# The attention sums of the first sample: eight one-column passes on TensorE, or four transposes and a VectorE sum

## The chip, the cores and the metric

The kernel runs on the 8 cores of one Trainium2 chip. Each core takes 4 of the 32 samples and nothing is exchanged between cores. The time is that of the slowest core in device microseconds, a median of several runs. The profile comes from one execution and shows the slowest core of it (core 3) unless another is named.

## The reference

Two graph layers, each with a residual, on `x` of 32 x 256 x 512 (B x C x N):

```python
h = jnp.maximum(_layernorm(x, axis=-1), 0.0)
# layer 0, with wm = adj
q = jnp.einsum('c,bcn->bn', wq, h)
k = jnp.einsum('c,bcn->bn', wk, h)
scores = q[:, None, :] + k[:, :, None]
scores = jnp.where(scores > 0, scores, 0.01 * scores)
att = jax.nn.softmax(scores, axis=-1)
agg = jnp.einsum('bcn,bmn->bcm', h, att)
x = x + jax.nn.relu(jnp.einsum('oc,bcm->bom', wm, agg) + bm[None, :, None])
...
# layer 1: h again from the new x; z_l, z_g, v = h times three weights; two
# 256 x 256 kernels per sample from the Gram matrices of z_l and z_g, masked by
# adj, each row divided by its sum, mixed by a gate; x = x + (K v) W_O
```

What matters here is the softmax of layer 0: the attention weights are formed without their divisor, and each column of messages is then multiplied by the inverse of the sum of the weights over n. The kernel computes these 512 sums per sample.

## The kernel before

Each core works through its B = 4 samples in TURNS = 6 turns of a software pipeline. In turn t, stage a (layer 0) handles sample t, stage b (the Gram part of layer 1) handles sample t - 1 and stage k (the last product) sample t - 2. Turn 0 has only stage a, and beside it the preparation of the weights. The order on each engine is written out by hand: one block of code for each engine (SyncE L337, GpSimd from L379, ScalarE from L460, VectorE from L691, TensorE from L1103), with semaphores between them. Every queue runs its instructions in the order of the code. Every fp32 product is split into a high and a low part, so that each product is three passes: `*_hi` is ScalarE's copy to the narrower format, `*_lo` VectorE's subtraction (`low_part`, L244). All transposes of TensorE are recorded with line L1105 (`turned`).

Stage a of one sample, as far as the change touches it:

- VectorE forms `att` (four tiles of 128 x 512, L923), and `attention_sum` adds the four to `att_sum` [128, 512] (L932 to L936; the second addition uses `inv_sum` as `pair_sum`). The sum over the 128 partitions is still open.
- TensorE's `sum_attention` (L1244) does it. In turns 1 to 3 it transposes the four 128 x 128 parts of `att_sum` into bank 3 of PSUM, and VectorE's `invert_sums` (L938) then sums each over its free axis (`reduce_sum`, L944) to `sum_cols` [128, 4]. In turn 0 four products with `ones_col`, a column of ones, give the 4 columns directly in bank 3 (L1253; an unsplit fp32 product is recorded as two passes, so eight).
- VectorE takes the reciprocal `inv_cols` (L948). TensorE waits for it and `spread` (four transposes of a column repeated 128 times, L1113) writes the inverse sums as rows to bank 3. ScalarE copies these to `inv_sum` (L642).
- VectorE's `scale_messages` (L901, L903) multiplies the two message tiles in PSUM by `inv_sum`. ScalarE adds the bias and applies relu (L662), VectorE adds the residual (L1026) and takes the statistics (L699, L704). `var2` (L1038) goes to GpSimd, which makes `rstd2` by a power (`inverse_deviation`, L391). VectorE makes `shift2` (L1045) and normalises one tile (L1048), ScalarE the other (L672). TensorE then transposes both in `turn_nodes` (L1105) for turn 1.

TensorE's order in turn 0 around the sums: `high_messages(0, 0)`, `(0, 1)`, `(1, 0)` (L1264, L1265), `sum_attention()`, `high_messages(1, 1)`, `low_messages(0, 0)` (L1273), the wait for `inv_cols_made` and the spread, `low_messages(0, 1)`, `(1, 0)`, `(1, 1)`, then the fold of two weights (L1123, L1132, L1134, whose last part waits for VectorE's `fold_low(2)`), `next_features_high` (L1299, L1301, which wait for sample 1's `h1_hi`), `turn_nodes(0)`, `next_features_low` (L1309). The `low_messages(1, ...)` wait for the second half of `att_lo`.

VectorE's order in turn 0: `attention()`, `features_low(1)`, `attention_sum()`, `attention_low(0)`, `invert_sums()`, `attention_low(1)` (both `att_lo`, L244), `norm_stats(1)` (L699, L704 for sample 1), the wait for `inv_sum_made`, `scale_messages(0)`, `scale_messages(1)`, `fold_low(2, (0,))` (L244, recorded as `z_lo`), the residual and statistics of sample 0 with `fold_low(2, (1,))` between, then `var2`, `shift2` and the normalising.

GpSimd in turn 0: the constants (L380 to L384), `fold_low(3)` (L418), then behind `att_split[1]` (the second `att_lo`) `weight_low_first(0)` (`w_lo`, L425), `norm_terms(1)` (L398, L391, L400, L403) for sample 1, and `rstd2` (L391). ScalarE in turn 0, behind the copy to `inv_sum`: relu of the messages (L662), one weight copy (L484), `first_norm(1)` (four passes, L471), which waits for `shift1` of GpSimd, then `fold_move((1,))` (L564) and the normalising of tile 1 (L672).

Of the kernel before, what the change touches and what calls it, by code (L numbers as in the profile page):

```python
# [18 lines left out]
P = 128  # L19
# [5 lines left out]
AX_X = mybir.AxisListType.X  # L25
# [6 lines left out]
def program(nc, x, adj, adj_t, small_in, w_lang_t, w_grav_t, w_fold, out):  # L32
# [4 lines left out]
    DT = D // P  # L37
    assert C == 2 * P and D == 4 * P and B % 2 == 0 and B >= 4

    with ExitStack() as ctx:  # L40
        def sb(name, shape, dt=F32):
            return ctx.enter_context(nc.sbuf_tensor(name, shape, dt))
# [5 lines left out]
            return [sem(f"{name}_{k}") for k in range(n)]  # L48

        ident = sb("ident", [P, P])  # L50
        ones_col = sb("ones_col", [P, 1])[:]
        minus_half = sb("minus_half", [P, 4])
        adj_off = sb("adj_off", [P, CT, C])
        adj_t_hi = sb("adj_t_hi", [P, CT, C + 2], F32R)
# [41 lines left out]
        att_sum = sb("att_sum", [P, D])  # L96
        sum_cols = sb("sum_cols", [P, DT])
        inv_cols = sb("inv_cols", [P, DT])
# [26 lines left out]
        bank = ctx.enter_context(nc.psum_tensor("bank", [P, 8, 512], F32))  # L125
# [15 lines left out]
        consts_made = sem("consts_made")  # L141
# [51 lines left out]
        sum_cols_ready = sem("sum_cols_ready")  # L193
        sum_cols_made = sem("sum_cols_made")
        inv_cols_made = sem("inv_cols_made")
# [182 lines left out]
        @block.gpsimd  # L378
        def _(pool):  # L379
            nc.gpsimd.memset(ident[:], 0.0).then_inc(ident_made, 1)  # L380
            nc.gpsimd.memset(ones_col, 1.0).then_inc(consts_made, 1)
            nc.gpsimd.memset(minus_half[:], -0.5).then_inc(consts_made, 1)
            pool.wait_ge(ident_made, 1)
            nc.gpsimd.affine_select(out=ident[:], in_=ident[:], compare_op=ALU.not_equal, fill=1.0, base=0,  # L384
                                    pattern=[[-1, P]], channel_multiplier=1).then_inc(ident_made, 1)
            pool.wait_ge(consts_made, 2)

            def inverse_deviation(var, rstd, var_made, rstd_made, count):

# [38 lines left out]
            for t in range(TURNS):  # L428
                has_k, has_b, has_a, has_n = which(t)
                a, b, k = t, t - 1, t - 2  # L430
                n, a_count, b_count = t + 1, t + 1, t
# [28 lines left out]
        def _(act):  # L460
# [24 lines left out]
                                     ACT.Copy).then_inc(w_hi_made[k][part], 1)  # L485


            act.wait_ge(consts_made, 2)
            nc.scalar.activation(att_c[:], minus_half[:], ACT.Exp)
            act.wait_ge(small_loaded, 16)  # L490
            nc.scalar.activation(adj_t_hi[:, :, C:C + 2], wqk, ACT.Copy).then_inc(adj_hi_made, 1)
# [21 lines left out]
            for t in range(TURNS):  # L513
                has_k, has_b, has_a, has_n = which(t)
                a, b, k, n = t, t - 1, t - 2, t + 1
                k_count, b_count, a_count, n_count = t - 1, t, t + 1, t + 2
# [178 lines left out]
        def _(dve):  # L695
# [102 lines left out]
            for t in range(TURNS):  # L798
                has_k, has_b, has_a, has_n = which(t)
                a, b, k, n = t, t - 1, t - 2, t + 1  # L800
                k_count, b_count, a_count = t - 1, t, t + 1
# [65 lines left out]
                if has_k:  # L867

                    dve.wait_ge(deg_mixed, k_count)
                    for ct in range(CT):  # L870
                        last = nc.vector.tensor_scalar(grav[:, ct, :], grav[:, ct, :], deg[:, 2 + ct:3 + ct], None,
                                                       ALU.mult)
# [9 lines left out]
                if has_k:  # L882
                    dve.wait_ge(grav_scaled, k_count)
                    for ct in range(CT):
                        last = nc.vector.scalar_tensor_tensor(
                            out=lang[:, ct, :], in0=lang[:, ct, :], scalar=deg[:, ct:ct + 1], in1=grav[:, ct, :],
                            op0=ALU.mult, op1=ALU.add)
# [49 lines left out]

                def invert_sums():  # L938

                    if a == 0:  # L940
                        dve.wait_ge(sum_cols_ready, 1)
                    else:
                        dve.wait_ge(sum_cols_ready, a_count)
                        nc.vector.reduce_sum(sum_cols[:], bank[:, 3, :].rearrange("p (n m) -> p n m", n=DT),  # L944
                                             AX_X).then_inc(sum_cols_made, 1)
                        dve.wait_ge(sum_cols_made, max(a, 2 * a - 2))
                    if a < 2:
                        nc.vector.reciprocal(inv_cols[:], bank[:, 3, 0:DT] if a == 0 else sum_cols[:]).then_inc(  # L948
                            inv_cols_made, 1)
                        return  # L950
                    nc.vector.reciprocal(inv_cols[:], sum_cols[:]).then_inc(sum_cols_made, 1)
                    dve.wait_ge(sum_cols_made, 2 * a - 1)
                    nc.vector.tensor_copy(wide, inv_cols[:].unsqueeze(1).to_broadcast([P, P // DT, DT])).then_inc(
                        inv_cols_made, 1)

# [50 lines left out]
                if has_a:  # L1006
# [40 lines left out]
                    for ct in range(1 if t == 0 else CT):  # L1047
                        last = nc.vector.tensor_scalar(normed2[:, ct, :], x2[:, a % 2, ct, :], mv2[:, ct, 0:1],  # L1048
                                                       rstd2[:, ct:ct + 1], ALU.subtract, ALU.mult)
# [53 lines left out]
        def _(pe):  # L1103
            def turned(dst, src, done=None):
                last = nc.tensor.transpose(dst, src, ident[:])  # L1105
                if done is not None:
                    last.then_inc(done, 1)
# [78 lines left out]
                                   normed2[:, ct, d * P:(d + 1) * P], ht_ready[h] if s == ct == 1 else None)  # L1186

            pe.wait_ge(ident_made, 2)
            pe.wait_ge(consts_made, 2)

            for _ in range(WARM_UP):
                turned(bank[:, 7, 0:P], ident[:])
# [4 lines left out]
            for t in range(TURNS):  # L1197
# [46 lines left out]
                def sum_attention():  # L1244

                    pe.wait_ge(att_summed, 3 * a_count)
                    if a > 0:
                        for n in range(DT):
                            turned(bank[:, 3, n * P:(n + 1) * P], att_sum[:, n * P:(n + 1) * P],
                                   sum_cols_ready if n == DT - 1 else None)  # L1250
                        return
                    for n in range(DT):
                        last = nc.tensor.matmul(bank[:, 3, n:n + 1], att_sum[:, n * P:(n + 1) * P], ones_col,  # L1253
                                                start=True, stop=True)
                    last.then_inc(sum_cols_ready, 1)

                def high_messages(pair, ct):

# [312 lines left out]
```

## Time and profile before

| | us |
|---|---|
| median of 3 runs | 170.31 |
| lowest and highest | 169.21, 170.86 |
| the profiled execution, its own time | 170.56 |
| its span on the slowest core (3) | 168.5 |
| spans of cores 0 to 7 | 166.8, 166.5, 166.7, 168.5, 166.1, 168.2, 167.2, 166.0 |

The span runs from the first to the last instruction of a core; the profiled execution's own time is 2.06 us more. Engines are named PE (TensorE's products), PEld (TensorE's weight loads, which overlap them), DVE (VectorE), ACT (ScalarE), POOL (GpSimd), SPq (SyncE's queue). Times in rows are us from the start of the span.

### The profile page before, as it was taken

To read this page: it belongs to the slowest core of one execution; us is meant where nothing else is said; L and a number is where in the kernel's file an instruction comes from. 1 tells how busy PE (TensorE), PEld (TensorE's weight loads), DVE (VectorE), ACT (ScalarE), POOL (GpSimd) and SP (SyncE) were. 2 spreads that over 40 slices of the span, in tenths; PEclk is the share of its full clock that TensorE was granted. 3 is DMA by queue.
4 is the path that set the end of the run, shared out by engine and by line. 5 is a ranking of instruction groups with operands and counts; after the bars stand their busy time and mean duration, and the time that the engine had idled before them with its cause. 6 is when DMAs were issued, how large, how long until landed. Compare 5 with 4: busy or idle time off the path is not lost.

```text
span 168.5 us, 2884 instructions; the slowest of 8 cores (166.0 to 168.5 us)
## 1 busy us (share of the span) xinstructions
PE 161.3 (96%) x1081; PEld 146.2 (87%) x1081; DVE 141.9 (84%) x371; ACT 85.5 (51%) x149; POOL 22.3 (13%) x40
## 2 busy tenths in 40 slices
PE   6999999999999999999999999999999999999970
PEld 6998788899989989999889899998898999987660
DVE  0799999699999999999998989979999894159960
ACT  3388829778993525464925135625061546423200
POOL 1303263160030040011000400000004000020000
PEclk9999999999999999999999999999999999999998
DMA  5899501900000030000020000000020000000052
GB/s 125 269 318 282 182 12 24 257 32 6 0 0 4 3 122 0 0 4 2 0 106 22 0 0 0 4 0 0 9 118 4 0 0 4 0 0 0 0 204 49
DMA packets 3325, 9.10 MB, mean 54 GB/s; under 512 B 496, under 2 KB 752, under 8 KB 3312
## 3 DMA queue, kind: packets, MB, share of 16 engines
q1 hardware_dynamic: 3168, 8.91, 17.0%
q8 instruction: 9, 0.15, 0.4%
q14 instruction: 4, 0.03, 0.1%
q10 hardware_dynamic: 144, 0.00, 0.0%
HBM read 6.82 MB, written 2.10 MB: 53 GB/s over the span
## 4 chain that ended last, share of the span: by engine, by line
PE 87%; DVE 8%; issue 1%; POOL 1%; ACT 0%; POOLq 0%; DVEq 0%
PE bank L249 15%; PE bank L251 15%; PE bank L250 15%; PE bank L1105 13%; PE bank L1264 5%; PE bank L1231 5%; PE bank L1230 5%; PE bank L1265 4%; PE bank L1273 4%; PE bank L1288 2%; PE bank L1123 1%; DVE stats L699 1%; PE bank L1132 1%; PE bank L1134 1%; DVE msg L903 1%
## 5 line engine op out<-in xcount | busy, mean ns | idle before, releaser
L249 PE MATMUL bank<-ht_hi,w_lo 128*128 128x256 f32 x120 | 33.9, 282 | 0.0
L251 PE MATMUL bank<-ht_hi,w_hi 128*128 128x256 f32 x120 | 33.3, 277 | 0.0
L250 PE MATMUL bank<-ht_lo,w_hi 128*128 128x256 f32 x120 | 33.3, 277 | 0.0
L249 PEld LDWEIGHTS bank<-ht_hi,w_lo 128*128 128x128 f32 x120 | 22.6, 189 | 0.1
L250 PEld LDWEIGHTS bank<-ht_lo,w_hi 128*128 128x128 f32 x120 | 22.5, 188 | 0.1
L251 PEld LDWEIGHTS bank<-ht_hi,w_hi 128*128 128x128 f32 x120 | 22.5, 188 | 0.0
L531 ACT ACTIVATE z_hi<-bank 128x512 fp32r<-128x512 f32 x16 | 9.4, 589 | 12.0 <-PE bank L251 12.0
L1231 PE MATMUL bank<-z_half,z_hi 128*128 128x256 f32 x64 | 15.5, 283 | 0.0
L1230 PE MATMUL bank<-z_hi,z_lo 128*128 128x256 f32 x64 | 15.5, 283 | 0.0
L391 POOL TENSOR_TENSOR rstd<-var,minus_half 128x2 f32<-128x2 f32 x7 | 5.8, 822 | 62.2 <-DVE var L1038 61.9
L244 DVE TENSOR_TENSOR z_lo<-bank,z_hi 128x512 fp32r<-128x512 f32 x16 | 11.0, 685 | 3.2 <-ACT z_hi L531 2.9
L249 PE MATMUL bank<-wvo_hi,ht_lo 128*128 128x512 f32 x32 | 13.5, 423 | 0.0
L1264 PE MATMUL bank<-att_hi,ah_lo 128*128 128x512 f32 x32 | 12.9, 405 | 0.1
L251 PE MATMUL bank<-wvo_hi,ht_hi 128*128 128x512 f32 x32 | 12.6, 394 | 0.0
L1265 PE MATMUL bank<-att_hi,ah_hi 128*128 128x512 f32 x32 | 12.5, 392 | 0.0
L250 PE MATMUL bank<-wvo_lo,ht_hi 128*128 128x512 f32 x32 | 12.5, 390 | 0.0
L1231 PEld LDWEIGHTS bank<-z_half,z_hi 128*128 128x128 f32 x64 | 12.2, 191 | 0.1
L1230 PEld LDWEIGHTS bank<-z_hi,z_lo 128*128 128x128 f32 x64 | 12.2, 191 | 0.1
L606 ACT ACTIVATE att_hi<-att 128x1024 fp32r<-128x1024 f32 x8 | 8.1, 1054 | 5.9 <-DVE att L923 5.9
L502 ACT ACTIVATE u_hi<-bank 128x512 fp32r<-128x512 f32 x6 | 3.6, 601 | 14.7 <-PE bank L251 14.7
L539 ACT ACTIVATE z_half<-z_hi 128x512 fp32r<-128x512 f32 x16 | 10.1, 634 | 0.5
L557 ACT ACTIVATE y_gram<-bank 128x512 f32<-128x512 f32 x8 | 4.8, 597 | 9.9 <-PE bank L1231 9.7
(201 smaller groups left out, 416.4 us busy)
## 6 DMA issues: line engine op xcount, KB each, us to landing
xs<-in_x SPq DMA_DIRECT2D x3, 512.0 KB, 6.1
y_gram<-in_w_fold SPq DMA_DIRECT2D x2, 512.0 KB, 7.0
y_gram<-in_w_lang_t SPq DMA_DIRECT2D x2, 512.0 KB, 4.9
out_x<-x SPq DMA_DIRECT2D x2, 512.0 KB, 2.8
out_x<-x SPq DMA_DIRECT2D x3, 256.0 KB, 2.6
xs<-in_x SPq DMA_DIRECT2D x2, 256.0 KB, 4.0
lang_grav<-in_w_fold SPq DMA_DIRECT2D x1, 512.0 KB, 9.0
x<-in_w_fold SPq DMA_DIRECT2D x1, 512.0 KB, 10.1
```

What stands on the lines that cost most here:

```text
L244: nc.vector.tensor_tensor(lo, full, hi.bitcast(F32), ALU.subtract).then_inc(done, 1)
L249: nc.tensor.matmul(dst, lhs_lo, rhs_hi, start=(begins and n == 0), stop=False)
L250: nc.tensor.matmul(dst, lhs_hi, rhs_lo, start=False, stop=False)
L251: last = nc.tensor.matmul(dst, lhs_hi, rhs_hi, start=False, stop=(ends and n == len(pairs) - 1))
L531: nc.scalar.activation(z_hi[:, w, 2 * h:2 * h + 2, :], bank[:, 4 + 2 * w + h, :].rearrange("p (t c) -> p t c", t=2), ACT.Copy).then_inc(z_ ...
L539: nc.scalar.activation(z_half[:, w, rows, :], z_hi[:, w, rows, :].bitcast(F32), ACT.Copy, scale=0.5).then_inc(z_half_made[w][h], 1)
L606: nc.scalar.activation(att_hi[:, 2 * h:2 * h + 2, :], att[:, 2 * h:2 * h + 2, :], ACT.Copy).then_inc(att_hi_made[h], 1)
L1105: last = nc.tensor.transpose(dst, src, ident[:])
L1230: nc.tensor.matmul(dst, z_lo[:, w, e, nodes], z_hi[:, w, e, :], start=n == 0, stop=False)
L1231: last = nc.tensor.matmul(dst, z_hi[:, w, e, nodes], z_half[:, w, e, :], start=False, stop=n == DT - 1)
L1264: nc.tensor.matmul(dst, ah_lo[:, n, outs], att_hi[:, n, :], start=n == 0, stop=False)
L1265: nc.tensor.matmul(dst, ah_hi[:, n, outs], att_hi[:, n, :], start=False, stop=False)
```

## The change

In turn 0 too, `sum_attention` transposes the four parts of `att_sum` and `invert_sums` sums them on VectorE; the column of ones, its memset and its count in `consts_made` go, and the counts of `sum_cols_made` rise by one.

```diff
-        ones_col = sb("ones_col", [P, 1])[:]
...
-            nc.gpsimd.memset(ones_col, 1.0).then_inc(consts_made, 1)
             nc.gpsimd.memset(minus_half[:], -0.5).then_inc(consts_made, 1)
...
-            pool.wait_ge(consts_made, 2)
+            pool.wait_ge(consts_made, 1)
...
-            act.wait_ge(consts_made, 2)
+            act.wait_ge(consts_made, 1)
...
                 def invert_sums():
 
-                    if a == 0:
-                        dve.wait_ge(sum_cols_ready, 1)
-                    else:
-                        dve.wait_ge(sum_cols_ready, a_count)
-                        nc.vector.reduce_sum(sum_cols[:], bank[:, 3, :].rearrange("p (n m) -> p n m", n=DT),
-                                             AX_X).then_inc(sum_cols_made, 1)
-                        dve.wait_ge(sum_cols_made, max(a, 2 * a - 2))
+                    dve.wait_ge(sum_cols_ready, a_count)
+                    nc.vector.reduce_sum(sum_cols[:], bank[:, 3, :].rearrange("p (n m) -> p n m", n=DT),
+                                         AX_X).then_inc(sum_cols_made, 1)
+                    dve.wait_ge(sum_cols_made, max(a_count, 2 * a - 1))
                     if a < 2:
-                        nc.vector.reciprocal(inv_cols[:], bank[:, 3, 0:DT] if a == 0 else sum_cols[:]).then_inc(
-                            inv_cols_made, 1)
+                        nc.vector.reciprocal(inv_cols[:], sum_cols[:]).then_inc(inv_cols_made, 1)
                         return
                     nc.vector.reciprocal(inv_cols[:], sum_cols[:]).then_inc(sum_cols_made, 1)
-                    dve.wait_ge(sum_cols_made, 2 * a - 1)
+                    dve.wait_ge(sum_cols_made, 2 * a)
...
-            pe.wait_ge(consts_made, 2)
+            pe.wait_ge(consts_made, 1)
...
                 def sum_attention():
 
                     pe.wait_ge(att_summed, 3 * a_count)
-                    if a > 0:
-                        for n in range(DT):
-                            turned(bank[:, 3, n * P:(n + 1) * P], att_sum[:, n * P:(n + 1) * P],
-                                   sum_cols_ready if n == DT - 1 else None)
-                        return
                     for n in range(DT):
-                        last = nc.tensor.matmul(bank[:, 3, n:n + 1], att_sum[:, n * P:(n + 1) * P], ones_col,
-                                                start=True, stop=True)
-                    last.then_inc(sum_cols_ready, 1)
+                        turned(bank[:, 3, n * P:(n + 1) * P], att_sum[:, n * P:(n + 1) * P],
+                               sum_cols_ready if n == DT - 1 else None)
```

## Rows read from the trace of the kernel before

**Rows 1.** The page: shares of the span in the chain that ended last, by engine.

```profile
PE 87%; DVE 8%; issue 1%; POOL 1%; ACT 0%; POOLq 0%; DVEq 0%
```

**Rows 2.** The chain in order of time: start us, length us, what.

```profile
29.80 0.71 POOL rstd L391
30.74 0.83 ACT att L672
31.61 1.09 PE bank L1105 x8
```

**Rows 3.** Waits of TensorE's weight loads, whole span: us in total, times, longest.

```profile
PEld bank L1105 <- DVE lang_grav L885: 0.7, 2, 0.5
PEld bank L1264 <- issue: 0.5, 1, 0.5
...
PEld bank L1105 <- issue: 0.4, 1, 0.4
PEld bank L1105 <- ACT att L672: 0.3, 1, 0.3
```

**Rows 4.** Timeline of TensorE's weight loads, turn 0: start, length, what, idle before.

```profile
20.07 0.97 PEld L1253 LDWEIGHTS bank<-ones_col,att_sum 128*128 128x128 f32 x8 [0.20 <-DVE att_sum L936]
20.96 0.19 PEld L1264 LDWEIGHTS bank<-att_hi,ah_lo 128*128 128x128 f32 x1
...
22.24 0.58 PEld L1105 LDWEIGHTS bank<-ident,inv_cols 128*128 128x128 f32 x4
22.79 1.23 PEld L1273 LDWEIGHTS bank<-att_lo,ah_hi 128*128 128x128 f32 x6
```

**Rows 5.** The same in turn 1.

```profile
47.70 0.59 PEld L1105 LDWEIGHTS bank<-ident,att_sum 128*128 128x128 f32 x4
48.26 0.19 PEld L1264 LDWEIGHTS bank<-att_hi,ah_lo 128*128 128x128 f32 x1
```

**Rows 6.** Timeline of VectorE, turn 0.

```profile
19.94 1.22 DVE L244 TENSOR_TENSOR att_lo<-att,att_hi 128x1024 fp32r<-128x1024 f32 x1
21.17 0.18 DVE L948 RECIPROCAL inv_cols<-bank 128x4 f32<-128x4 f32 x1
21.27 1.20 DVE L244 TENSOR_TENSOR att_lo<-att,att_hi 128x1024 fp32r<-128x1024 f32 x1
...
23.69 0.25 DVE L704 BATCH_NORM_AGGREGATE mv<-stats 128x2 f32<-128x6 f32 x2
24.10 1.29 DVE L903 TENSOR_TENSOR msg<-bank,inv_sum 128x512 f32<-128x512 f32 x2 [0.16 <-PE bank L1273]
```

**Rows 7.** Timeline of VectorE, turn 1.

```profile
48.16 1.22 DVE L244 TENSOR_TENSOR att_lo<-att,att_hi 128x1024 fp32r<-128x1024 f32 x1
49.29 0.69 DVE L944 TENSOR_REDUCE sum_cols<-bank 128x4 f32<-128x512 f32 x1
50.01 0.18 DVE L948 RECIPROCAL inv_cols<-sum_cols 128x4 f32<-128x4 f32 x1
50.10 1.19 DVE L244 TENSOR_TENSOR att_lo<-att,att_hi 128x1024 fp32r<-128x1024 f32 x1
```

**Rows 8.** Timeline of ScalarE, turn 0.

```profile
30.05 0.57 ACT L564 ACTIVATE msg<-bank 128x512 f32<-128x512 f32 x1
```

**Rows 9.** Timeline of GpSimd, turn 0.

```profile
22.54 2.40 POOL L425 TENSOR_TENSOR w_lo<-y_gram,w_hi 128x1024 fp32r<-128x1024 f32 x1 [4.51 <-DVE att_lo L244]
...
25.30 1.25 POOL L391 TENSOR_TENSOR rstd<-var,minus_half 128x2 f32<-128x2 f32 x1
```

**Rows 10.** The same of core 7.

```profile
25.29 0.70 POOL L391 TENSOR_TENSOR rstd<-var,minus_half 128x2 f32<-128x2 f32 x1
```

**Rows 11.** Windows: stretch, us, TensorE busy (instructions), granted clock, DMA share, GB/s.

```profile
1.60:8.40 6.80, 6.80 (x39) 1.00 0.85 241
8.40:31.60 23.20, 23.01 (x124) 1.00 0.57 175
...
164.00:168.50 4.50, 0.00 (x0) 0.87 0.28 64
```

## The prediction

> **What bounds the kernel now.** I read the views from the widest to the narrowest. The page comes first [rows 1]: the chain that ended last runs on TensorE for 87% of the span and on VectorE for 8%. So nearly every microsecond before the last stage is TensorE's, and a change counts only if it shortens TensorE's queue or makes it wait. The chain in order of time [rows 2] shows where the other engines have their say: from VectorE's `scale_messages` (L903, at 24.10 [rows 6]) to 31.61 us the chain is not TensorE's. It goes through VectorE (scaling, residual, statistics), GpSimd's power for `rstd2` (L391), ScalarE's normalising pass (L672), and back to TensorE with the eight transposes of `turn_nodes`. What TensorE does meanwhile, the fold of the weights and the next sample's first products, is filler: it ends 0.27 us too early, which the waits of its weight loads show as a wait for ScalarE's L672 [rows 3]. From there to the last stage that table has no wait of TensorE above 0.3 us at a time, since its 0.7 on VectorE and its 0.4 fall in the last stage, behind 150 us. So a delay of `turn_nodes` goes through to the end one for one, and a gain that TensorE makes before 31.34 us (31.61 less 0.27) is lost in the same wait. Turn 0's attention sum lies just ahead of that chain.
>
> **The change, part by part.**
>
> *The four sums on TensorE.* The eight one-column passes (four products, each recorded as two passes) start loading at 20.07, and the load after them starts at 20.96 [rows 4]: 0.89 us. Turn 1 already does the new thing: its four transposes start loading at 47.70, the next load at 48.26 [rows 5]: 0.56 us. Removed 0.89, added 0.56: TensorE is 0.33 us earlier. The pace when starting from a wait is perhaps 0.44 (the four loads of the spread, 22.24 to 22.79, take 0.55, so I keep 0.56). The transposes are thus done at about 20.8, well before VectorE wants them.
>
> *The sum and the reciprocal on VectorE.* Turn 1 has the whole sequence as it will be [rows 7]: from the start of `att_lo`'s first half to that of the reduction 1.13 us (48.16 to 49.29), to the reciprocal 0.72 (50.01), to the second half of `att_lo` 0.09 (50.10). Together 1.94. Turn 0 has 19.94, 21.17, 21.27 [rows 6]: 1.33. So VectorE gets 0.61 us later at the second `att_lo`: 21.88 in place of 21.27. This is less than the reduction's own 0.69, because today's reciprocal waits for the passes (it starts at 21.17, where the pace of turn 1 would allow 21.07), and that 0.1 goes. Bounds: 0.61 if the sums are there in time, 0.72 if the reduction waits as the reciprocal does.
>
> *What the first delay meets.* The reciprocal ends near 21.97 and today 21.35. TensorE would reach the spread of the inverse sums at 22.24 less 0.33 = 21.91, so it waits about 0.1 us and the spread comes no later than now. The next block, `low_messages(1, ...)`, waits for the second `att_lo`, which now ends at about 22.47 and will at 23.08; TensorE's third load behind the spread falls at about 23.15 (22.79 and two steps), so it is neither hurried nor held: a second place where the 0.33 is lost. Queued behind these waits are only the fold's products, which nothing waits for before the next turn.
>
> *What lies on the path.* VectorE's queue behind the second `att_lo` is the next sample's statistics, then `scale_messages`. The aggregates end at 23.94 now (23.69 + 0.25), and `scale_messages` starts at 24.10 [rows 6], having waited 0.16 for TensorE's messages. With 0.61 added the aggregates end at 24.55 and the messages are long there, so that wait goes: 24.10 becomes 24.55. The cost on the path is 0.61 - 0.16 = 0.45 us. From here every step hangs on the one before, through GpSimd's 0.71 at 29.80 to L672 at 30.74 [rows 2], so `shift2` and L672 are 0.45 later, and `turn_nodes` starts at 32.06.
>
> *ScalarE's queue.* L672 stands behind the fold's copy at 30.05 to 30.62 [rows 8], which stands behind the first normalising of sample 1, which waits for GpSimd, which waits for the second `att_lo` (`w_lo` at 22.54, [rows 9]). That chain gets 0.61 later as well. The copy would end at 31.23, and L672 may start at 30.74 + 0.45 = 31.19. So the two meet within 0.05 us. I take 0.45 for the path, with 0.5 as likely.
>
> *TensorE's next features.* Their second half needs ScalarE's second tile, also 0.6 later, so TensorE will stop there for a few tenths; it then has until 32.06, so this is part of the same wait, which grows from 0.27 to about 0.7 in sum.
>
> *The rest.* GpSimd loses one memset of 0.1 us in the first microsecond. The identity behind it may be some 0.03 us earlier, but the products after the warm-up wait for loads and ScalarE, so nothing. The counts that VectorE waits for in turns 1 to 3 rise by one, because turn 0 now adds one to `sum_cols_made`; the same instructions stand in the same order, so these cost nothing. No DMA and no queue's order is touched; the loads that wait for the fold's low parts start 0.45 us later and are needed in turn 1, 0.45 us later as well.
>
> *Sum.* Span 168.5 + 0.45 = 168.95 us on the slowest core; with the 2.06 us that lie around the span in the profiled execution (170.56 - 168.5) it is 171.01, which is 0.26% above its own 170.56. On the median of the runs, 170.31, it makes **170.8 us**.
>
> *A rule weighed.* The 39 warm-up transposes from 1.60 to 8.40 us, TensorE's only work there, run at a granted clock of 1.00, the level of 2.4 GHz [rows 11]. The Trainium skill (TensorE: Matmul & The Clock Gate, Part 4) says that transposes don't count as work for the clock in the way that products do, so it speaks against trading products for transposes. By the row the four cost what turn 1 shows; by the rule the clock could fall behind them, which is counted in the last rival.
>
> **The rivals.**
>
> *The forecast: VectorE's reduction shows, less its slack.* +0.45 us, 170.8. For it: the chain of rows, each link measured in this kernel, and a VectorE chain in which each step waits for the one before. Against: two queues meet within 0.05 us.
>
> *Faster: the reduction is hidden and TensorE's saving comes through.* This needs `turn_nodes` to be limited by TensorE's own queue. The gain would be the 0.33 us saved: 170.31 - 0.33 = 170.0. Against it stands the wait of 0.27 in rows 3: today TensorE already arrives too early, so to gain, the VectorE chain would have to become shorter although an instruction is added to it.
>
> *Slower: ScalarE's queue becomes the later one.* GpSimd's power for sample 1's deviation takes 1.25 us on this core and 0.70 on core 7 [rows 9, 10], with the same operands. The difference, 0.55, is a hold by VectorE, whose own fold subtraction starts at the same 25.30. If the shift makes such a hold come on top of the 0.61, ScalarE's copy ends at 30.62 + 0.61 + 0.55 = 31.78, and L672 starts about 1.04 later than 30.74 rather than 0.45. It decides from an added hold of 0.05 us. Time 170.31 + 1.04 = 171.35. For it: GpSimd's start moves by 0.61 and VectorE's subtraction by 0.45, so they no longer start together. Against it: VectorE will then be first, as on this core now, so the 1.25 already holds most of it. The Trainium skill (SBUF — State Buffer, SBUF: two separate sides) says that the port pair of the two engines is locked for a whole instruction, and that a VectorE instruction with two SBUF inputs holds off GpSimd's reads; the two durations agree with that.
>
> *Slower: the clock.* TensorE's waits around 31 us grow from 0.27 to about 0.7. If the granted clock fell to its lower level (1.2 GHz) behind them, the work up to the first copies of turn 1, some 3 us, would take twice as long: +3, 173.3. It decides from the first fall of the clock. In the rows the clock is below 1.00 only from 164 us on, where TensorE has no work at all; from 8.40 to 31.60 it is 1.00 [rows 11], although the wait of 0.5 us at turn 0's first messages (L1264) lies in there [rows 3].
>
> **How the numbers follow.** Forecast 0.72, faster 0.08, ScalarE's queue 0.15, clock 0.05. The first three all lie within 1% (1.7 us, about what a measurement can tell from no change), the last one above. The runs of before themselves spread from 169.21 to 170.86, so I add a little on both sides: faster 0.02, within 1% 0.93, slower 0.05. The range reaches from the faster rival less some spread, 169.7, to ScalarE's queue and some spread, 171.7.
>
> **What would show it.** Right: four loads of 0.14 us with `att_sum` in turn 0 and the next load 0.56 us after them; a reduction of 0.69 us at about 21.1 and the reciprocal at 21.8; `scale_messages` at 24.5 to 24.6 without a wait; `turn_nodes` at 32.0 to 32.1, with a wait before it on ScalarE; from there a constant offset of 0.45 to the end. Wrong: `scale_messages` still waiting for TensorE (the faster case), L672 starting right behind the copy and not behind `shift2` (ScalarE's queue), a granted clock under 1.00 between 20 and 40 us (the clock), or a distance that changes between turn 1 and the end, which would mean that TensorE is not what carries the delay.

## The result, and the profile after

| | before | after |
|---|---|---|
| median of 20 runs each, us | 169.97 | 170.77 |
| lowest and highest | 169.09, 170.86 | 170.41, 171.65 |
| profiled execution: its time, span of its slowest core | 170.56, 168.5 (core 3) | 170.74, 168.9 (core 1) |

The ratio is 1.0048, with a 95% interval of 1.0028 to 1.0068: the change costs 0.8 us (0.5 to 1.2), where 0.45 was forecast. That the time falls on the predicted 170.8 says little: the median of before from 20 runs is 0.34 lower than the 170.31 of the 3 runs that the forecast built on, and this hides the 0.35 by which the difference was too small. The page of after, its chain by engine, against [rows 1]:

```profile
PE 76%; DVE 11%; DMA 4%; POOL 3%; ACT 2%; issue 2%; SPq 0%; POOLq 0%
```

GpSimd and ScalarE had 1% and 0% of the chain; now they have 3% and 2%. (Most of TensorE's fall from 87 to 76% lies ahead of the change: up to 20 us the chain of this core runs through a load of 6.57 us and through VectorE.) The chain in order of time says where (core 1; start, length, what):

```profile
20.56 1.14 DVE att_lo L243
21.70 0.61 DVE sum_cols L939
...
22.51 1.12 DVE att_lo L243
...
23.70 1.48 POOL w_lo L423
...
26.19 0.74 POOL var L396
...
31.71 0.71 ACT h_hi L469
32.42 0.48 ACT msg L562
32.90 0.71 ACT att L670
...
33.66 1.09 PE bank L1099 x8
```

From the second `att_lo` it doesn't go on through VectorE, as in [rows 2], but through GpSimd's `w_lo` and four small operations, then down ScalarE's whole queue, its tile 1 (`att`) right behind the fold's copy (`msg`), to `turn_nodes` (L1099, x8). On TensorE the sums take 0.40 us from their first load to the next one, against 0.89 in [rows 4]:

```profile
20.61 0.43 PEld L1099 LDWEIGHTS bank<-ident,att_sum 128*128 128x128 f32 x4 [0.19 <-DVE att_sum L934]
21.01 0.19 PEld L1252 LDWEIGHTS bank<-att_hi,ah_lo 128*128 128x128 f32 x1
```

TensorE's waits name the engine that is late: [rows 3] had 0.3 us for ScalarE in turn 0, after has 1.1 for sample 1's second tile and 0.4 for tile 1 (us in total, times, longest):

```profile
PEld bank L1287 <- ACT h_hi L469: 1.1, 1, 1.1
...
PEld bank L1099 <- ACT att L670: 0.4, 1, 0.4
```

Why GpSimd got slower is seen when its operations stand beside VectorE's. Before, on core 3, GpSimd and then VectorE:

```profile
25.02 0.19 POOL L398 TENSOR_SCALAR var<-mv 128x2 f32<-128x2 f32 x1
...
26.63 0.19 POOL L400 TENSOR_SCALAR shift<-mv 128x2 f32<-128x2 f32 x1
26.97 0.19 POOL L403 TENSOR_TENSOR shift<-shift,rstd 128x2 f32<-128x2 f32 x1
```

```profile
25.30 0.68 DVE L244 TENSOR_TENSOR z_lo<-lang_grav,z_hi 128x512 fp32r<-128x512 f32 x1
25.90 0.68 DVE L1026 TENSOR_TENSOR x<-xs,msg 128x512 f32<-128x512 f32 x1
```

After, on core 1:

```profile
23.70 2.41 POOL L423 TENSOR_TENSOR w_lo<-y_gram,w_hi 128x1024 fp32r<-128x1024 f32 x1 [5.14 <-DVE att_lo L243]
26.19 0.73 POOL L396 TENSOR_SCALAR var<-mv 128x2 f32<-128x2 f32 x1
27.00 1.02 POOL L389 TENSOR_TENSOR rstd<-var,minus_half 128x2 f32<-128x2 f32 x1
28.11 0.73 POOL L398 TENSOR_SCALAR shift<-mv 128x2 f32<-128x2 f32 x1
28.99 0.46 POOL L401 TENSOR_TENSOR shift<-shift,rstd 128x2 f32<-128x2 f32 x1
```

```profile
21.61 0.69 DVE L939 TENSOR_REDUCE sum_cols<-bank 128x4 f32<-128x512 f32 x1
...
22.42 1.20 DVE L243 TENSOR_TENSOR att_lo<-att,att_hi 128x1024 fp32r<-128x1024 f32 x1
...
24.85 0.25 DVE L702 BATCH_NORM_AGGREGATE mv<-stats 128x2 f32<-128x6 f32 x2
25.02 1.25 DVE L901 TENSOR_TENSOR msg<-bank,inv_sum 128x512 f32<-128x512 f32 x2
26.19 0.68 DVE L243 TENSOR_TENSOR z_lo<-lang_grav,z_hi 128x512 fp32r<-128x512 f32 x1
26.79 0.68 DVE L1020 TENSOR_TENSOR x<-xs,msg 128x512 f32<-128x512 f32 x1
...
28.11 0.68 DVE L243 TENSOR_TENSOR ht_lo<-lang_grav,ht_hi 128x512 fp32r<-128x512 f32 x1
28.71 0.68 DVE L1020 TENSOR_TENSOR x<-xs,msg 128x512 f32<-128x512 f32 x1
```

Before, `var` starts at 25.02, 0.28 us ahead of VectorE's subtraction `z_lo` at 25.30. After, both start at 26.19, and `var` ends 0.05 after `z_lo`. From there each GpSimd operation falls beside a VectorE one with two operands in SBUF (`z_lo`, `x<-xs,msg`, `ht_lo`, `x<-xs,msg`). The two `shift` operations too end 0.05 after one of them; the power, which takes 0.70 when free [rows 10], ends 0.55 after. So the four take 0.73, 1.02, 0.73 and 0.46 us, in place of 0.19, 1.25 [rows 9], 0.19 and 0.19. The Trainium skill (SBUF — State Buffer, SBUF: two separate sides) describes an exclusive port pair that one engine keeps for a whole instruction; these pairs of rows agree with that.

To compare cores whose loads land at different times, distances are taken from the start of the last addition to `att_sum`. They are equal on the eight cores within 0.05 us, but for core 7 before, whose `rstd` took 0.70 (us, before and after):

| from the last addition to the start of | before | after | |
|---|---|---|---|
| the reciprocal | 1.84 | 2.46 | +0.62 |
| `scale_messages` | 4.77 | 5.15 | +0.38 |
| GpSimd's `w_lo` | 3.21 | 3.83 | +0.62 |
| GpSimd's last `shift` | 7.64 | 9.12 | +1.48 |
| VectorE's `shift2` | 11.21 | 11.55 | +0.34 |
| ScalarE's tile 1 (L672, L670) | 11.41 | 12.93 | +1.52 |
| `turn_nodes` | 12.28 | 13.79 | +1.51 |
| from there to the start of the last residual | 131.6 | 131.9 | +0.3 |

So every core reaches its last residual 1.8 us later, and the measured time grows by only 0.8. Two things are left to explain: the 0.3 behind turn 0, and the missing 1.0.

*The 0.3.* TensorE's loads of the `w` products in turn 1 follow each other more slowly. Before, core 0, thirty loads from the first row to the second:

```profile
41.21 0.19 PEld L249 LDWEIGHTS bank<-ht_hi,w_lo 128*128 128x128 f32 x1
...
44.61 0.19 PEld L249 LDWEIGHTS bank<-ht_hi,w_lo 128*128 128x128 f32 x1
```

After, core 1, thirty loads again:

```profile
41.90 0.19 PEld L248 LDWEIGHTS bank<-ht_hi,w_lo 128*128 128x128 f32 x1
...
45.43 0.19 PEld L248 LDWEIGHTS bank<-ht_hi,w_lo 128*128 128x128 f32 x1
```

That is 3.40 against 3.53 us, 113.3 against 117.7 ns a load, at a granted clock of 1.00 in both. With `ones_col` gone, each SBUF tensor allocated behind it lies 32 bytes lower: `w_hi`, for one, at byte 23360 of a partition in place of 23392.

*The missing 1.0.* The time from the start of the last residual to the end of the span is 2.8 to 3.4 us on all cores of after. Before it is 5.2 on cores 3 and 5, 3.9 on core 0, and 2.7 to 3.4 on the other five. On these three a ninth block of TensorE's instructions (queue q8) is fetched within the span. The DMA view of before, core 3, from 160 us in slices of 0.25 us:

```profile
GB/s 0 25 344 385 279 16 0 123 360 385 180 0 0 238 377 389 324 225 307 209 49 12 0 0 0 0 0 8 8 12 4 0 0 0 0 0 0 0 0 0
...
q8 instruction: 1, 0.02, 1.2%
```

The same of after, core 1:

```profile
GB/s 0 0 0 0 0 0 0 0 0 0 0 254 385 361 49 0 25 352 393 262 16 0 131 377 393 328 303 254 254 33 25 0 0 0 0 0 0 0 0 0
```

Before, the stores are nearly done at 165.5, then a few small packets land from 166.75 to 167.75. After, they end in one piece and no q8 packet is there. Of the window from 164.75 to 165.00 before, in which the q8 packet starts (at 164.88), the DMA view says:

```profile
q8 instruction: 1, 0.02, 48.8%
```

48.8% of 16 engines for 0.25 us is 1.95 us, so the packet lasts until 166.83, and the nine last store packets follow one another from 166.82. On core 5 the two times are 166.54 and 166.53. So on the two cores with the longest tails the last stores come when the fetch is through. On core 0 the fetch was over at 163.50, 2.1 us before the last store packet, and what makes its tail longer is not shown.

### The profile page after: what moved, and what is told of

Read it like the earlier page. It is cut to its first block, busy times and chain, and to the rows that moved or that the text cites. A ratio compares the mean times of both kernels' runs of the same rounds, so it can differ in the third digit from the quotient of the medians.

```text
span 168.9 us, 2876 instructions; the slowest of 8 cores (167.8 to 168.9 us)
## 1 busy us (share of the span) xinstructions
PE 160.9 (95%) x1077; PEld 144.6 (86%) x1077; DVE 142.5 (84%) x372; ACT 85.5 (51%) x149; POOL 23.4 (14%) x39
## 4 chain that ended last, share of the span: by engine, by line
PE 76%; DVE 11%; DMA 4%; POOL 3%; ACT 2%; issue 2%; SPq 0%; POOLq 0%
PE bank L248 15%; PE bank L250 15%; PE bank L249 15%; PE bank L1099 9%; PE bank L1225 5%; PE bank L1224 5%; DMA inv_sum<-in_adj_t 4%; PE bank L1261 3%; PE bank L1253 3%; PE bank L1252 3%; PE bank L1276 2%; DVE att L921 2%; DVE att_lo L243 1%; ACT h_hi L469 1%; POOL w_lo L423 1%
## 5 line engine op out<-in xcount | busy, mean ns | idle before, releaser
L250 PE MATMUL bank<-wvo_hi,ht_hi 128*128 128x512 f32 x32 | 12.6, 394 | 0.0
L1253 PE MATMUL bank<-att_hi,ah_hi 128*128 128x512 f32 x32 | 12.6, 392 | 0.0
```

The lines of the kernel that those rows point to most:

```text
L250: last = nc.tensor.matmul(dst, lhs_hi, rhs_hi, start=False, stop=(ends and n == len(pairs) - 1))
L1253: nc.tensor.matmul(dst, ah_hi[:, n, outs], att_hi[:, n, :], start=False, stop=False)
```

## The experiments

Each was run beside the kernel before on the same chip. In the profiles of 1 to 4, cores 4 to 7 had a granted clock of 0.98 to 0.99, so distances are those of cores 0 to 3 there. "To `turn_nodes`" and "to the end" are the two distances above (before: 12.28 and 131.6).

**1. GpSimd alone made later.** Kernel before, with two small GpSimd operations behind `w_lo` in turn 0:

```diff
+        spare = sb("spare", [P, 4])
...
+                if t == 0:
+                    for n2 in range(2):
+                        nc.gpsimd.tensor_scalar(spare[:, 2 * n2:2 * n2 + 2], minus_half[:, 0:2], -1.0, 0.0, ALU.mult, ALU.add)
                 if has_n:
                     norm_terms(n)
```

> The kernel before, with two small operations (128x2) on GpSimd in turn 0 between w_lo and the four operations that make sample 1's deviation and shift; nothing else changes, and the result is the same. Both theories are read from the distance between the start of the last attention addition and the first transposes of turn_nodes: 12.28 us before, 13.79 after the change. Theory of holds (GpSimd's small operations fall under VectorE's subtractions and additions with two SBUF operands and each waits for the end of one): a push of some 0.4 us moves them out of their gap, they come out at 0.5 to 0.7 us apiece in place of 0.2, shift ends 1.1 to 1.5 us later, ScalarE's fold copy ends near 31.9 and turn_nodes is 1.0 to 1.5 us later (distance 13.3 to 13.8), time 0.6 to 1.0% above before. Rival (plain queue: the push of 0.4 is all): ScalarE's copy ends 0.4 later, turn_nodes 0.3 later (distance 12.6), time within 0.3% of before.

Measured: 172.56 against 170.24, ratio 1.0142 (1.0084 to 1.0199). To `turn_nodes` 13.45 on cores 0 to 3. GpSimd, core 2, where VectorE's `z_lo` starts at 25.10:

```profile
24.68 0.35 POOL L449 TENSOR_SCALAR spare<-minus_half 128x2 f32<-128x2 f32 x2
25.09 0.74 POOL L399 TENSOR_SCALAR var<-mv 128x2 f32<-128x2 f32 x1
25.91 1.02 POOL L392 TENSOR_TENSOR rstd<-var,minus_half 128x2 f32<-128x2 f32 x1
27.02 0.73 POOL L401 TENSOR_SCALAR shift<-mv 128x2 f32<-128x2 f32 x1
27.90 0.46 POOL L404 TENSOR_TENSOR shift<-shift,rstd 128x2 f32<-128x2 f32 x1
```

The two extra operations last 0.35 us together and cost 1.17 at `turn_nodes`, with the durations of after and with VectorE and TensorE untouched. The 1.7 us more from there to the end (133.3), which also puts the time above the expected 0.6 to 1.0%, was not foreseen. It builds up over all later turns, and it led to the addresses, since `spare` moves the tensors behind it too; no run separates that move from the two operations.

**2. The reduction alone.** Kernel before, with a reduction of `att_sum` on VectorE in turn 0; TensorE's passes stay:

```diff
                         dve.wait_ge(sum_cols_ready, 1)
+                        nc.vector.reduce_sum(sum_cols[:], att_sum[:].rearrange("p (n m) -> p n m", n=DT), AX_X)
```

> The kernel before with its eight one-column passes, and the VectorE reduction alone added in turn 0 (of att_sum from SBUF, its result used by nobody), so VectorE's part of the change without TensorE's. Theory (VectorE's added 0.7 us does it all, first by pushing GpSimd behind w_lo): distance from the last attention addition to turn_nodes 13.7 to 14.0, time as after the change or up to 0.1 us more, 1.004 to 1.009. Rival (the transposes or TensorE's order have a part in it): distance clearly under 13.5.

Measured: 170.60, ratio 1.0016 (0.9988 to 1.0044). To `turn_nodes` 13.75 on cores 0 to 3, 131.6 from there to the end. So the reduction brings nearly all of turn 0's loss by itself, and the 0.3 behind it is no part of it. The time stayed below the expected 1.004 to 1.009, and cores 4 to 7 lost only 0.7 (`turn_nodes` at 12.98 to 13.06). With the lower clock there (0.94 on core 4 from 20 to 34 us) `z_lo` came later by more than `var` did, and `var` was ahead of it again; core 4:

```profile
26.27 0.19 POOL L398 TENSOR_SCALAR var<-mv 128x2 f32<-128x2 f32 x1
```

```profile
26.36 0.68 DVE L244 TENSOR_TENSOR z_lo<-lang_grav,z_hi 128x512 fp32r<-128x512 f32 x1
```

A lead of 0.09 us at the start was enough for `var` to go free, although it ends inside `z_lo`. On cores 4 to 7 of 1 and 3 too `var` led by 0.3 us or more and took 0.19, with 13.0 and 12.4 to 12.6 to `turn_nodes`.

**3. The transposes alone.** Kernel after without the reduction in turn 0; the sums of sample 0 are left out (the reciprocal takes four columns of the transposed sums):

```diff
+                    if a == 0:
+                        nc.vector.reciprocal(inv_cols[:], bank[:, 3, 0:DT]).then_inc(inv_cols_made, 1)
+                        return
                     nc.vector.reduce_sum(sum_cols[:], bank[:, 3, :].rearrange("p (n m) -> p n m", n=DT),
...
```

> The changed kernel without the reduction in turn 0: four transposes, and the reciprocal is taken of the first four columns of bank 3, so the sums of sample 0 are left out. Theory: VectorE is 0.1 us earlier than before at the second att_lo, nothing else on the path changes, distance to turn_nodes 12.1 to 12.3, time 0.998 to 1.001 of before. Rival (transposes cost more than they show): distance over 12.4. Turn 1's products run at 113 ns apart before and at 117.5 after the change; if the transposes or the place of the code cause that, it is 117.5 here and the time about 0.3 us more.

Measured: 170.03, ratio 0.9993 (0.9969 to 1.0018). The expectation missed: to `turn_nodes` 13.06 on cores 0 to 3, not 12.1 to 12.3. TensorE's saving is real, since `scale_messages` comes 0.34 us earlier (4.43), but it pulls `z_lo` over GpSimd's `var` just as the delay pushed `var` under `z_lo`; core 0:

```profile
24.67 0.73 POOL L396 TENSOR_SCALAR var<-mv 128x2 f32<-128x2 f32 x1
```

```profile
24.67 0.68 DVE L243 TENSOR_TENSOR z_lo<-lang_grav,z_hi 128x512 fp32r<-128x512 f32 x1
```

A change that shortens both engines here still ends 0.78 later. What decides is whether `var` starts clear ahead of `z_lo`: with a lead of 0.09 us (2, core 4) it went free, with one of 0.01 or less it was held.

**4. The order on GpSimd turned round.** Kernel after, with `weight_low_first(0)` behind `norm_terms(1)`:

```diff
-                if t == 0:
-                    pool.wait_ge(att_split[1], 1)
-                    weight_low_first(0)
...
                     norm_terms(n)
+                if t == 0:
+                    weight_low_first(0)
```

> The changed kernel with GpSimd's w_lo moved behind sample 1's four small operations. They then run while VectorE scales the messages, which reads one operand from PSUM. Theory of holds, mild form: the four take 0.2, 0.7, 0.2, 0.2 us and end at about 26.5, ScalarE's copy is no longer late, turn_nodes is bound by VectorE's shift2 only: distance 12.6. Strong form (GpSimd's w_lo of 2.4 us, now running beside VectorE's two-operand instructions, holds these for its whole length in turn): VectorE is up to 2.4 us later, distance 13.5 to 15. Rival (GpSimd has no part in the delay): distance stays at 13.8.

Measured: 171.30, ratio 1.0061 (1.0044 to 1.0079). `norm_terms` is early (its last operation starts at 7.20 in place of 9.12), but now `w_lo` (27.58 to 29.96) is first and VectorE's fold subtraction is held by it; core 2:

```profile
28.21 2.31 DVE L243 TENSOR_TENSOR ht_lo<-lang_grav,ht_hi 128x512 fp32r<-128x512 f32 x1
```

It took 0.68 in all other kernels. To `turn_nodes` 14.25, later than in any other: the hold works in both directions, and the long GpSimd operation is the dangerous one.

**5. The old addresses under the change.** Kernel after, with an unused tensor in the place of `ones_col`:

```diff
+        sb("pad", [P, 1])
         minus_half = sb("minus_half", [P, 4])
```

> The changed kernel with an unused tensor of one column left in the place of ones_col, so that every tensor behind it has the address that it had before the change (in the change as made they all move down by 32 bytes). The result is the same. Theory (the address sets TensorE's pace in part): the products of turn 1 are 113 ns apart as before, not 117.5; from turn_nodes to the last residual 131.6 us in place of 131.9; the way to turn_nodes stays at 13.8; time 0.3 us (0.2%) under the changed kernel, about 1.003 of before. Rival (the pace comes from the order of work): 117.5 and 131.9 stay.

Measured: 170.57 against 169.24, ratio 1.0068 (1.0045 to 1.0090). To `turn_nodes` 13.78, to the end 131.6; thirty loads on core 0:

```profile
42.39 0.19 PEld L250 LDWEIGHTS bank<-ht_lo,w_hi 128*128 128x128 f32 x1
...
45.79 0.19 PEld L250 LDWEIGHTS bank<-ht_lo,w_hi 128*128 128x128 f32 x1
```

3.40 us, before's pace. The time itself did not show it: 1.003 was expected, and the 0.3 us is less than these intervals tell apart.

**6. The new addresses alone.** Kernel before, with `ones_col` allocated last; no instruction changes:

```diff
-        ones_col = sb("ones_col", [P, 1])[:]
...
         kt_lo = sb("kt_lo", [P, CT, C], F32R)
+        ones_col = sb("ones_col", [P, 1])[:]
```

> The kernel before with one line moved: ones_col is allocated behind every other tensor, so each tensor behind its old place lies 32 bytes lower, as in the changed kernel; no instruction is changed, added or moved. If TensorE's slower loads come from the addresses alone: turn 0 as before (from the last attention addition to turn_nodes 12.2 to 12.35 us), loads of turn 1 spaced by 117.5 ns where before has 113.3, and 131.9 us from turn_nodes to the last residual where before has 131.6; so +0.3 us on cores whose tail is equal, and a ninth block of TensorE's instructions on some cores still, as the program is as long as before's. If the slower loads came from something else in the change: 113.3 ns and 131.6 us.

Measured: 169.62 against 169.22, ratio 1.0018 (0.9991 to 1.0046), too small to tell from nothing in the time. But to `turn_nodes` 12.28 and to the end 131.9 on all eight cores; thirty loads on core 0:

```profile
41.26 0.19 PEld L249 LDWEIGHTS bank<-ht_hi,w_lo 128*128 128x128 f32 x1
...
44.80 0.19 PEld L249 LDWEIGHTS bank<-ht_hi,w_lo 128*128 128x128 f32 x1
```

3.54 us. With the run before, this puts the 0.3 on the addresses and on nothing else. Why the loads go slower there was not tried.

**7. TensorE's program shorter, and longer.** Kernel before with 29, and with 37, warm-up transposes for 33; kernel after with 37:

```diff
-        WARM_UP = 33
+        WARM_UP = 29
```

> The kernel before with 29 warm-up transposes in place of 33, so that TensorE's program is 8 instructions shorter, as the change makes it by another way. The result is the same. Theory (before the change, a ninth block of TensorE's instructions is fetched at the end in some cores, beside the last stores, and holds these up): 8 fetches on every core, tail from the last residual to the end 2.7 to 3.4 us on all, and not 4 to 5.3 on some; distances to turn_nodes 12.3 and on to the last residual 131.6 as before; time 0.995 to 0.997 of before, lowest time about the same. Rival (the tail's spread comes from the memory): some cores still at 4 to 5 us, time 1.000.

> The changed kernel with 37 warm-up transposes in place of 33, so that TensorE's program has the length it had before the change. The result is the same. Theory of the ninth fetch: it comes back on some cores at the end, tails of 4 to 5.3 us on some of these, time 0.5 to 1.2 us over the changed kernel: 1.007 to 1.011 of before. Rival: tails 2.7 to 3.4 us as in the changed kernel, 1.005.

> The kernel before with 37 warm-up transposes for 33: four instructions more for TensorE, at a place where it waits for loads anyway. If the ninth block of TensorE's instructions beside the last stores hangs on how far the program reaches into that block, the ninth fetch shows on most cores (before has it on 3 of 8), tails of 3.3 to 5.3 us from the last residual to the end of the span on those cores, more runs above 170.3 and a median 0.3 to 1 us above before; the distances up to the last residual stay at 12.3 and 131.6. If the length of the program has nothing to do with it, the fetch shows on as few cores as before and the time is the same within 0.2 us.

Measured: before with 29: 168.88 against 169.24, ratio 0.9974 (0.9954 to 0.9994), tails of 2.7 to 2.9 on all cores, no ninth block. After with 37: 171.50, ratio 1.0147 (1.0110 to 1.0184), so 1.3 us more than experiment 10 finds with 33 and above the expected 1.011; but its profile has no long tail, and the ninth block only on three cores, after their spans had ended. On core 6, the slowest, `turn_nodes` came 1 us late: VectorE's last addition to `att_sum` took 1.68 us in place of 0.69 (19.54 to 21.22), beside a fold subtraction of GpSimd (18.19 to 20.67), so it ends 0.55 after that one as `ht_lo` did in experiment 4. The rest of the 1.3 is not explained. Before with 37: 169.52 against 169.22, ratio 1.0006 (0.9986 to 1.0027), and the ninth block on one core, with a tail of 3.5. This last one speaks against the simple theory that a program which reaches further into the block has it fetched more often.

**8. The repair of GpSimd's order in time.** Kernel after, with sample 1's `var1` made on VectorE between the two message scalings:

```diff
-                nc.gpsimd.tensor_scalar(var1[:], mv1[:, :, 1], LN_EPS, 1.0, ALU.add, ALU.mult).then_inc(var1_made, 1)
+                if count > 1:
+                    nc.gpsimd.tensor_scalar(var1[:], mv1[:, :, 1], LN_EPS, 1.0, ALU.add, ALU.mult).then_inc(var1_made, 1)
...
                         scale_messages(ct)
+                        if t == ct == 0:
+                            dve.wait_ge(mv1_made, 1)
+                            nc.vector.tensor_scalar(var1[:], mv1[:, :, 1], LN_EPS, None, ALU.add).then_inc(var1_made, 1)
```

> The changed kernel with sample 1's variance term (an addition on 128x2) made by VectorE between the two scalings of the messages in turn 0, so GpSimd has three small operations in place of four. The result is the same. Theory of holds: GpSimd's power starts beside the first subtraction before this locks it out, shift is ready about 1 us sooner (8.1 to 8.7 us behind the last attention addition in place of 9.6), turn_nodes at 12.7 to 13.1 in place of 13.8, time 0.7 to 1.0 us under the changed kernel, 0.999 to 1.001 of before. Rival (VectorE's own queue is the bound): 0.1 later than the changed kernel, 13.9.

Measured: 169.88 against 169.24, ratio 1.0018 (0.9994 to 1.0042). To `turn_nodes` 13.06. GpSimd's power, core 1, is free again; the two behind it still take 0.40 and 0.46 in place of 0.19, but end in time:

```profile
25.57 0.70 POOL L389 TENSOR_TENSOR rstd<-var,minus_half 128x2 f32<-128x2 f32 x1 [0.20 <-DVE var L1013]
26.24 0.40 POOL L399 TENSOR_SCALAR shift<-mv 128x2 f32<-128x2 f32 x1
26.79 0.46 POOL L402 TENSOR_TENSOR shift<-shift,rstd 128x2 f32<-128x2 f32 x1
```

Now VectorE's `shift2` (12.00) leads again, as in the forecast: it carries the reduction's 0.34 and 0.45 for the operation put there.

**9. Both repairs.** Kernel after with the edits of 5 and 8.

> The changed kernel with both repairs: an unused tensor in the place of ones_col, so that the addresses are those of before, and the variance of sample 1's first normalising made on VectorE between the two message scalings, so that GpSimd's four small operations run before VectorE's fold subtraction. If the parts add up: 13.06 us from the last attention addition to turn_nodes (as with the second repair alone), 131.6 from there to the last residual with loads at 113.3 ns (as with the first alone), tails of 2.7 to 3.4 without a ninth block: 0.7 above before in the first, nothing in the second, and less in the tail on the cores where before has the long one, so within 0.4 us of before. If the repairs are not independent, one of the two distances is not what it was alone.

Measured: 169.66 against 169.22, ratio 1.0018 (0.9997 to 1.0038). To `turn_nodes` 13.06, to the end 131.6: the parts add up. The changed kernel at its best here is no faster than the one before.

**10. The change once more,** with the span of every core of both kernels kept:

> The changed kernel once more, beside runs of the kernel before that keep the span of every core. If the chain through GpSimd and the addresses are paid on every core, and part of it is given back only by the latest core of the kernel before: the mean over the eight cores of the span is 1.8 us longer (1.51 + 0.3), whatever the chip, while the span of the latest core lies some 0.6 above that mean in the changed kernel and 0.75 to 1.05 above it in the kernel before, and the time between span and total is 0.1 to 0.25 shorter; so the time is 1.0 to 1.6 us above before. If something else gives the time back, on every core: the mean over the cores differs by less than 1.5.

Measured: 170.51 against 169.27, ratio 1.0069 (1.0041 to 1.0097). Mean over the runs of each that the comparison takes (12 changed, 16 before), us:

| | before | changed | |
|---|---|---|---|
| mean span of the eight cores | 166.44 | 168.13 | +1.70 |
| span of the latest core above that mean | 0.88 | 0.48 | -0.40 |
| time above the latest core's span | 1.99 | 1.85 | -0.14 |
| time | 169.31 | 170.46 | +1.15 |

The differences are taken before rounding. The average core pays 1.70, near the 1.8 of the distances; of what comes back, 0.40 comes on the latest core and 0.14 outside the spans. Over all comparisons, the latest core lay more than 1.2 us above the mean in 19 of 90 such runs of before, in 6 of 41 of the kernels with TensorE's program as long or longer (1, 2, 6, and 7 with 37), and in 2 of 91 of those with it eight instructions shorter. In the profiles the ninth block stands within the span on 10 of 48 cores of the first two kinds and on none of 64 of the third. So the long tail goes with the length of TensorE's program, and with the block within the span: the tails of those ten cores are 3.5 to 5.2, of all others 3.4 at most. Only on the two longest do the last stores start as the fetch ends; on the other eight it ended 1.7 to 2.1 us before the last store packet, and that it causes their tails is argued, not shown. How often the long tail comes differs from comparison to comparison (6 of 23, 6 of 23, 2 of 28 and 5 of 16 runs of before).

## Why the prediction was right or wrong

- **VectorE 0.61 later at the second `att_lo`: right** (+0.62). The reduction took 0.69 and came 1.14 after `att_lo`.
- **TensorE's four transposes, 0.56: too dear.** They took 0.40 (loads at 20.61 and 21.01), nearer to the 0.44 that I had named and not taken. It changed nothing, since VectorE's reduction wasn't waiting for them. TensorE's waits came out longer than reckoned, 0.3 in place of 0.1 before the spread and 0.4 in place of none for the second `att_lo`, with only filler behind them, as the forecast had it.
- **The wait absorbed at `scale_messages`, 0.16: mis-sized.** It was 0.24. The scaling can start 0.17 behind the aggregates (24.85, 25.02), not 0.25. On VectorE's own chain the cost was 0.38, then 0.34 at `shift2`.
- **"I take 0.45 for the path, with 0.5 as likely": this step failed.** I had seen that GpSimd's chain moves 0.61 and VectorE's 0.45, and that ScalarE's queue would come within 0.05 us of the path. I set the added hold to nothing because "the 1.25 already holds most of it". But I looked only at `rstd`. The operation ahead of it, `var`, led `z_lo` by 0.28 us. With GpSimd 0.61 and VectorE 0.45 later it would have kept 0.12, which by experiment 2's 0.09 is enough; but VectorE's `z_lo` came only 0.35 later, by the mis-sized wait above, and nothing was left. Once `var` is held, the two behind `rstd` are held as well: +0.54, -0.23, +0.54 and +0.27 us, in sum 1.12. With the 0.62 that is 1.74 on ScalarE; less the 0.23 that its tile 1 had to spare (0.70 behind the copy before, 0.47 after), 1.51, as measured. The mechanism was the rival with 0.15, at 1.04 a third too small.
- **"GpSimd loses one memset ... so nothing": incomplete.** The tensor that went with it moved all those behind it, +0.3 by experiments 5 and 6. And eight instructions fewer on TensorE go with a shorter tail, about -1.0 in the first comparison (1.81 - 0.80), -0.6 in the second (1.81 - 1.17).
- **The faster rival** failed as argued: even with the reduction gone, TensorE's saving ended in a loss (3).
- **The clock:** 1.00 throughout the stretch with the wait of 1.1 us, so that rival didn't occur. Windows of after, core 1:

```profile
8.40:35.00 26.60, 25.28 (x135) 20.17 (x135) 22.52 (x45) 18.85 (x33) 8.61 (x8) 1.00 0.61 180
```

- **"The 39 warm-up transposes ... run at a granted clock of 1.00": misread.** The row prints 1.00 from the start, but their pace doubles at 6.90 us. Two windows of before, core 3:

```profile
1.60:6.90 5.30, 5.30 (x25) 5.30 (x26) 1.92 (x7) 1.34 (x3) 0.76 (x2) 1.00 0.80 211
6.90:8.40 1.50, 1.50 (x16) 1.49 (x14) 1.36 (x6) 1.35 (x3) 0.61 (x1) 1.00 1.04 347
```

  In the first window 25 take 5.30 us, 0.21 apart; in the second 14 start in 1.42 us (6.94 to 8.36), 0.11 apart, beside two that run on from before. That is about the ratio of the two levels (1.2 and 2.4 GHz), and TensorE had done nothing but transposes before the rise. The Trainium skill (TensorE: Matmul & The Clock Gate, Part 4) says that transposes don't count as TensorE's work in the same way. This trace differs, and it decides: here they alone came before a rise of the clock, and the four of the change brought no fall.

- **The offset constant from turn 0 to the end: wrong** by the 0.3, and the last stage gave back what no row of turn 0 could show. The forecast's size was right to 0.35 us by luck: errors of +1.06, +0.3 and about -1.0 nearly cancelled.

Of the kernels run, the one faster than both is the kernel before with four warm-up transposes fewer (0.26%, 0.06 to 0.46). The mean span of its cores is 0.23 us shorter, and its latest core 0.4 us nearer to the mean.

## What to carry to other kernels

When an edit shifts two engines by different amounts, list for the next few microseconds each pair of instructions that share the port pair, and ask which starts first and by how much: here a lead of 0.28 us shrank to nothing, and that decided over 1.1. An operation of 0.19 us ahead of the one that looks expensive is the place to look. And when a constant goes, compare the addresses of what is left and the count of instructions before taking a few tenths of a microsecond for the algorithm's.

## What the runs showed of the hardware

- GpSimd's `var` and `shift` operations on 128x2 took 0.19 us free and 0.40 to 0.74 beside VectorE's two-operand ones; VectorE's 128x512 subtraction took 0.68 free and 2.31 behind GpSimd's 128x1024 one. A lead at the start of 0.07 to 0.11 us left `var` free (cores 4 to 7 of experiment 2), one of 0.01 or less didn't. For the power it took less: within 0.01 us of `z_lo` it took 1.23 to 1.25 on seven cores of before, 0.02 ahead of it 0.70 on core 7.
- Moving the SBUF tensors behind `ones_col` by 32 bytes changed TensorE's load pace from 113.3 to about 118 ns in turn 1, 0.3 us in all. In experiment 1 the `w` tensors stay and those behind `spare` shift, and 1.7 us were lost behind turn 0; that the shift did it is not shown.
- A 16 KB block of instructions is fetched near the last stores in some executions. It took up to 1.95 us, and on the two cores where it was still under way the last nine store packets started only as it ended, with tails of 5.2 us where 2.7 to 3.4 is usual.
- Warm-up transposes alone went from 0.21 to 0.11 us apart at 6.90 us (core 3 before), with no other work on TensorE.
